# The front of a two-layer decoder: batch 0 projected by itself and first, the other batches between later steps

**Trace summary.** One profiled execution on the slowest core, in us unless ns is written; L12 is line 12 of the kernel. 1 busy time (PEld: TensorE's weight loads), 2 busy tenths in 40 slices (PEclk: granted clock), 3 DMA queues, 4 the chain that ended last, 5 costly groups with the idle time before them and its releaser, 6 DMA issues.

```text
span 431.2 us, 8341 instructions
## 1 busy us (share of the span) xinstructions
PE 367.0 (85%) x3250; PEld 225.3 (52%) x3250; DVE 255.2 (59%) x657; ACT 220.7 (51%) x405; POOL 93.6 (22%) x147
## 2 busy tenths in 40 slices
PE   0886966989998999899989798887878789699997
PEld 0643533647555655655666544544545465346637
DVE  2788766397666635633543585836764654778452
ACT  1497453695766596576517431575565324154120
POOL 3300056403726533070101120200200020010000
PEclk9999778999999999999999996998999978899999
DMA  8300000000002100000013000000000000000000
GB/s 286 137 1 2 0 0 2 1 0 2 2 2 83 70 2 2 2 2 2 2 21 146 0 2 1 2 3 2 3 2 5 0 2 0 0 2 0 26 0 24
DMA packets 4789, 8.99 MB, mean 21 GB/s; under 512 B 400, under 2 KB 3600, under 8 KB 4368
## 3 DMA queue, kind: packets, MB, share of 16 engines
q1 hardware_dynamic: 4752, 8.48, 5.7%
HBM read 7.95 MB, written 0.52 MB: 20 GB/s over the span
## 4 chain that ended last, share of the span: by engine, by line
PE 65%; DVE 17%; ACT 9%; issue 4%; POOL 3%; DMA 2%; SPq 0%; DVEq 0%; ACTq 0%
PE ps L524 5%; PE ps L650 5%; PE ps L499 4%; PE ps L911 4%; PE ps L931 4%; PE ps L662 3%; PE ps L913 3%; DVE regA L1494 3%; PE ps L568 3%; PE ps L487 2%; PE ps L729 2%; DMA cx<-in_ctx 2%; PE ps L673 2%; PE ps L786 2%; ACT regB L1084 2%
## 5 line engine op out<-in xcount | busy, mean ns | idle before, releaser
L1084 ACT ACTIVATE regA<-ps,shift,rnk 128x256 f32<-128x256 f32 x80 | 38.2, 575 | 9.4 <-PE ps L650 9.4
L1635 POOL TENSOR_TENSOR rnk<-ssq,half 128x8 f32<-128x8 f32 x24 | 40.7, 1697 | 2.0
L1494 DVE TENSOR_REDUCE regA<-ps 128x6 f32<-128x768 f32 x32 | 30.3, 954 | 18.0 <-PE ps L797 17.9
L1138 ACT ACTIVATE regA<-ps 128x768 f32<-128x768 f32 x32 | 25.7, 809 | 20.2 <-PE ps L801 20.0
L1620 POOL TENSOR_SCALAR rtmp<-mv 128x2 f32<-128x2 f32 x24 | 6.1, 253 | 135.0 <-DVE mv L1214 134.8
L1182 ACT ACTIVATE regA<-ps 128x512 f32<-128x512 f32 x18 | 10.7, 597 | 37.8 <-PE ps L911 37.8
L962 ACT ACTIVATE regA<-ps 128x256 f32<-128x256 f32 (+2 forms) x44 | 20.9, 503 | 17.6 <-PE ps L826 9.3
L1084 ACT ACTIVATE regB<-ps,shift,rnk 128x256 f32<-128x256 f32 x48 | 23.3, 576 | 2.9 <-PE ps L650 2.8
L477 PE MATMUL ps<-w_k,urow 128*128 128x128 f32 x40 | 8.4, 323 | 14.9 <-DVE urow L1220 14.7
L1595 DVE TENSOR_TENSOR regA<-regA,ps 128x512 f32<-128x512 f32 x18 | 12.4, 687 | 14.7 <-PE ps L913 12.9
L911 PE MATMUL ps<-uT,regB 128*128 128x512 f32 x36 | 21.0, 667 | 0.0
(11 more groups left out here) (296 smaller groups left out, 907.2 us busy)
## 6 DMA issues: line engine op xcount, KB each, us to landing
regB<-in_e SPq DMA_DIRECT2D x1, 1736.0 KB, 6.8
w_x<-in_xw SPq DMA_DIRECT2D x1, 1219.0 KB, 11.3
w_k<-in_k SPq DMA_DIRECT2D x1, 1157.0 KB, 6.7
regA<-in_h SPq DMA_DIRECT2D x1, 544.0 KB, 6.0
w_m<-in_m SPq DMA_DIRECT2D x1, 530.0 KB, 7.5
w_f<-in_f SPq DMA_DIRECT2D x1, 514.5 KB, 9.1
x<-in_x SPq DMA_DIRECT2D x1, 512.0 KB, 4.4
cx<-in_ctx SPq DMA_DIRECT2D x1, 512.0 KB, 8.8
```

What stands on the lines that cost most here:

```text
L1084: last = act.activation(pT[n % XH][:, 2 * v + kt, :], scores[:, kt, :], ACT.Exp, bias=shift[:, 1:2], scale=rnk[:, v, 2 * b + kt, n % XH:n ...
L1138: act.activation(pT1[:, (b - LAG) % 3, g:g + 2, :], two_banks(for_act, first, second)[:, :, 0:3 * P], ACT.Exp, scale=1.0 / 11.3125)\
L1494: vec.tensor_reduce(mx[:, b % 2, i, g:g + 2, :], scores, AX.X, ALU.max).then_inc(vec_free, banks)
L1635: pool.tensor_tensor(rnk[:, s, tile, :], ssq[:, s, tile, :], half[:, 0:XH], ALU.pow).then_inc(rnk_ready, 1)
```

**Timings so far.**

| what | value |
|---|---|
| time, median of 3 runs | 431.84 us (428.33 to 432.22) |
| profiled execution, its own time | 432.98 us |
| its span | 431.2 us |
| PE / DVE / ACT / POOL busy | 367.0 / 255.2 / 220.7 / 93.6 us |
| PE busy from 0 to 11 us | 0.00 us |
| PE busy from 11 to 75 us | 50.09 us, granted clock 0.66 from 40 to 50 us and 0.73 from 60 to 75 us |
| PE busy from 75 to 170 us | 89.53 us of 95, granted clock 0.97 to 1.00 |
| PE busy from 170 to 431 us | 227.35 us of 261 |
| chain that ended last: PE, DVE, ACT, issue, POOL, DMA | 65, 17, 9, 4, 3, 2% |

**Task.**

```python
h = layernorm(x)                                # 4 x 256 x 128
z, xBC, dt = split(h @ in_proj_w)               # 6 chunks of 128 columns, and 4 of dt
xBC = silu(causal_conv_4_taps(xBC) + conv_b)    # 4 chunks
dt = softplus(dt + dt_bias); da = -exp(A_log) * dt
y = scan(xBC, dt, da) + D * xBC[x]              # per batch, here as decay matrices and matmuls
x = x + rmsnorm(y * silu(z)) * norm_w @ out_proj_w
lat = layernorm(layernorm(x))                   # the "gain" of the kernel: two norms in one factor
c = layernorm(ctx)
q = l2norm(lat @ Wq); k, v = split([c; lat] @ Wkv); k = l2norm(k)
x = x + layernorm(softmax(8 q k^T, masked) v @ Wo)
```

**Patch.**

- The constants are two transfers: w_k keeps ident, ones, tri and gmask (768 columns), and w_l, sent last, holds the other 1,545 columns, used from layer 1 on. x comes in two halves, each with a semaphore.
- DVE norms batches 0 and 1 when the first half of x is there; its waits for the context and for w_m come later. PE turns batch 0, batch 1, and projects batch 0 (256 columns) between turns 2 and 3. dt follows the projection of batch 0's four convolved chunks.
- The projections have three groups: batch 0, batch 1, batches 2 and 3. The third lies in the attention of batch 0. Values of tiles 2 to 7 of the context also come later.
- ACT has two added 128x1 exponentials, after the silus of a group.
- The factor of two norms in a row is (v (1 + eps) + eps^2)^-1/2, two POOL operations in place of seven.

```diff
-SPEC_K = [("ident", 128), ("ones", 128), ("tri", 128), ("gmask", 384), ("dft", 768), ("idft", 512), ("keep", 1), ("sixteen", 1),
-          ("jmod", 8), ("bd", 128), ("permute", 128)]
+SPEC_K = [("ident", 128), ("ones", 128), ("tri", 128), ("gmask", 384)]
+SPEC_L = [("dft", 768), ("idft", 512), ("keep", 1), ("sixteen", 1), ("jmod", 8), ("bd", 128), ("permute", 128)]
...
-        ORDER = []
-        for n, c in enumerate((2, 3, 4, 5, 0, 1)):
-            ORDER.append(("in", 0, c))
-            if n == 5:
-                ORDER.append(("cum", 0, 0))
-            if n >= 2:
-                ORDER.append(("silu", 0, n))
-            ORDER.append(("context", n, 0) if n < B else ("value", 0, n - B))
...
-        ORDER += [("in", 1, 2)] + each("head", 0, 0) + [("front", 0, 0), ("in", 1, 3)] + each("turn", 0, 0) + [("grow", 0, 0), ("decay", 0, 0)]
-        ORDER += [("in", 1, 4), ("value", 0, 2), ("back", 0, 0), ("in", 1, 5), ("value", 0, 3), ("out", 0, 0)] + each("sum", 0, 0) + [("gain", 0, 0)]
-        ORDER += [("silu", 1, c) for c in (2, 3, 4, 5)] + [("in", 1, 0), ("value", 0, 4), ("in", 1, 1), ("value", 0, 5), ("front", 1, 0), ("grow", 1, 0)]
-        ORDER += [("rows2", 0, 0), ("latent", 0, 0)] + each("root", 0, 0) + each("head", 2, 0) + each("sum", 2, 0) + each("root", 2, 0)
-        ORDER += each("head", 1, 0) + [("decay", 1, 0)] + each("turn", 1, 0) + each("norm", 2, 0) + each("sum", 1, 0) + each("root", 1, 0)
+        GROUP = [slice(0, 1), slice(1, 2), slice(2, 4)]
+        ORDER = [("turn0", 0, 0), ("turn0", 1, 0), ("in", 0, 2), ("turn0", 2, 0), ("in", 0, 3), ("turn0", 3, 0), ("in", 0, 4), ("in", 0, 5), ("dt", 0, 0)]
+        ORDER += [("ctx_var", b, 0) for b in range(B)] + [("da", 0, 0)] + [("silu", 0, c) for c in (2, 3, 4, 5)]
+        ORDER += [("in", 0, 0), ("ctx_rows", 0, 0), ("ctx_rows", 1, 0), ("cum", 0, 0), ("in", 0, 1), ("exp_table", 0, 0), ("context", 0, 0), ("context", 1, 0)]
+        ORDER += [("front", 0, 0), ("ctx_rows", 2, 0), ("ctx_rows", 3, 0), ("context", 2, 0)] + each("head", 0, 0) + [("grow", 0, 0), ("in", 1, 2), ("decay", 0, 0)]
+        ORDER += [("context", 3, 0), ("value", 0, 0), ("back", 0, 0), ("in", 1, 3), ("value", 0, 1)] + each("turn", 0, 0) + [("in", 1, 4), ("out", 0, 0)]
+        ORDER += each("sum", 0, 0) + [("gain", 0, 0), ("in", 1, 5)] + [("silu", 1, c) for c in (2, 3, 4, 5)] + [("in", 1, 0), ("in", 1, 1), ("exp_table", 1, 0)]
+        ORDER += [("rows2", 0, 0), ("latent", 0, 0)] + each("root", 0, 0) + each("head", 2, 0) + each("sum", 2, 0) + each("root", 2, 0) + [("front", 1, 0), ("grow", 1, 0)]
+        ORDER += each("head", 1, 0) + each("norm", 2, 0) + [("decay", 1, 0)] + each("turn", 1, 0) + each("sum", 1, 0) + each("root", 1, 0)
...
-        LAST = {0: each("head", 0, 1), 1: [("rows2", 1, 0), ("front", 2, 0)] + each("value", 1, 0), 2: [("grow", 2, 0)] + each("turn", 0, 1) + each("sum", 0, 1),
-                3: each("head", 2, 1) + [("decay", 2, 0)] + each("sum", 2, 1) + each("root", 2, 1) + [("value", 0, 6), ("value", 0, 7)],
+        LAST = {0: [("in", 2, 2), ("in", 2, 3)] + each("head", 0, 1), 1: [("in", 2, 4), ("rows2", 1, 0), ("in", 2, 5)] + each("value", 1, 0),
+                2: [("silu", 2, c) for c in (2, 3, 4, 5)] + [("in", 2, 0), ("in", 2, 1)] + each("turn", 0, 1) + each("sum", 0, 1) + [("front", 2, 0), ("grow", 2, 0)],
+                3: each("head", 2, 1) + [("decay", 2, 0)] + each("sum", 2, 1) + each("root", 2, 1) + [("value", 0, 2), ("value", 0, 3)],
...
-            for b in range(B):
-                rows_turn(0, b)
-            pe.wait_ge(m_in, 16)
...
+                elif kind == "in":
+                    if (b, c) == (0, 2):
+                        pe.wait_ge(m_in, 16)
+                    act_has(("uT", 0, GROUP[b].stop - 1))
                     t = vec_bank(("in", b, c)) if c >= 2 else act_bank(("in", b, c))
-                    pe.matmul(t, M["in_w"][:, c * P:(c + 1) * P], uT[0][:, 2 * b:2 * b + 2, :], start=True, stop=True)\
+                    of = GROUP[b]
+                    pe.matmul(t[:, 0:(of.stop - of.start) * S], M["in_w"][:, c * P:(c + 1) * P], uT[0][:, of, :], start=True, stop=True)\
...
+                elif kind == "exp_table":
+                    act.activation(warm, ident[:, 0:1], ACT.Exp)
...
             vec.wait_ge(x_in, 16)
-            for b in range(B):
+            for b in range(2):
                 var(0, b, x)
-            vec.wait_ge(c_in, 16)
-            for b in range(B):
+            vec.wait_ge(x2_in, 16)
+            for b in range(2):
+                var(0, 2 + b, x)
                 rows(0, b, x)
...
-                    after(pool.tensor_scalar(t, v, EPS, None, ALU.add))
-                    after(pool.tensor_tensor(r, t, half[:, 0:2], ALU.pow))
-                    after(pool.tensor_tensor(t, r, r, ALU.mult))
-                    after(pool.tensor_tensor(t, t, v, ALU.mult))
-                    after(pool.tensor_scalar(t, t, EPS, None, ALU.add))
-                    after(pool.tensor_tensor(t, t, half[:, 0:2], ALU.pow))
-                    pool.tensor_tensor(r, r, t, ALU.mult).then_inc(ln_rstd, 1)
+
+                    after(pool.tensor_scalar(t, v, 1.0 + EPS, EPS * EPS, ALU.mult, ALU.add))
+                    pool.tensor_tensor(r, t, half[:, 0:2], ALU.pow).then_inc(ln_rstd, 1)
...
-            for dst, src, done in ((x, "x", x_in), (w_k, "k", k_in), (w_m, "m", m_in), (cx, "ctx", c_in), (w_x, "xw", xw_in),
-                                   (mask8, "mask", mask_in), (w_f, "f", f_in)):
+            sp.dma_start(x[:, 0:4, :], io["x"][:, 0:4, :]).then_inc(x_in, 16)
+            sp.dma_start(x[:, 4:8, :], io["x"][:, 4:8, :]).then_inc(x2_in, 16)
+            for dst, src, done in ((w_k, "k", k_in), (w_m, "m", m_in), (cx, "ctx", c_in), (w_x, "xw", xw_in), (mask8, "mask", mask_in), (w_f, "f", f_in), (w_l, "l", l_in)):
                 sp.dma_start(dst[:], io[src]).then_inc(done, 16)
```

More of the change, by code:

```diff
@@ L122, in decoder @@
         w_m, w_x, w_f = sb("w_m", [P, width(SPEC_M)]), sb("w_x", [P, width(SPEC_X)]), sb("w_f", [P, width(SPEC_F)])
-        w_k = sb("w_k", [P, width(SPEC_K)])
-        M, X0, F, K = columns(w_m, SPEC_M), columns(w_x, SPEC_X), columns(w_f, SPEC_F), columns(w_k, SPEC_K)
+        w_k, w_l = sb("w_k", [P, width(SPEC_K)]), sb("w_l", [P, width(SPEC_L)])
+        M, X0, F, K = columns(w_m, SPEC_M), columns(w_x, SPEC_X), columns(w_f, SPEC_F), columns(w_k, SPEC_K) | columns(w_l, SPEC_L)
         ident = K["ident"]
@@ L208, in decoder @@
         qkc = sb("qkc", [P, 1])
+        warm = sb("warm", [P, 1])
         shift = sb("shift", [P, 2])
@@ L337, in decoder @@
                 8: each("turn", 0, 2) + each("sum", 0, 2) + each("head", 2, 2), 9: each("sum", 2, 2) + each("root", 2, 2) + [("back", 3, 0)],
-                10: each("head", 1, 2) + each("norm", 2, 2), 11: each("turn", 2, 2) + each("turn", 1, 2) + each("sum", 1, 2),
+                10: each("head", 1, 2) + each("norm", 2, 2) + [("value", 0, 4), ("value", 0, 5)], 11: each("turn", 2, 2) + each("turn", 1, 2) + each("sum", 1, 2),
                 12: [("rows2", 3, 0)] + each("root", 0, 2) + each("value", 1, 2), 13: each("root", 1, 2) + [("halves", 0, 0)],
                 14: each("head", 0, 3), 15: each("turn", 0, 3) + each("sum", 0, 3),
-                16: each("head", 2, 3), 17: each("sum", 2, 3) + each("root", 2, 3), 18: each("head", 1, 3) + each("norm", 2, 3),
+                16: each("head", 2, 3), 17: each("sum", 2, 3) + each("root", 2, 3) + [("value", 0, 6), ("value", 0, 7)], 18: each("head", 1, 3) + each("norm", 2, 3),
                 19: each("turn", 2, 3) + each("turn", 1, 3) + each("sum", 1, 3), 20: each("root", 0, 3) + each("value", 1, 3), 21: each("root", 1, 3)}
@@ L681, in _ @@
                     act_has(("cr", "k", B - 1))
+                    pe.wait_ge(l_in, 16)
                     spectrum(b)
@@ L1022, in spread @@
                         act.activation(kst[:, j, p * 512:(p + 1) * 512], pbank(for_act, key), ACT.Identity, bias=K["sixteen"]).then_inc(act_free, 1)
-            for b in range(B):
[L1025 to L1031, removed]
             for kind, b, c in ORDER:
                 h = c
-                if kind == "in" and c >= 2:
+                if kind in ("in", "silu"):
+                    of = slice(GROUP[b].start * S, GROUP[b].stop * S)
+                    size = of.stop - of.start
+                if kind == "turn0":
+                    copy_uT(0, b)
+                elif kind == "dt":
+                    act.activation(ea, M["a_log"], ACT.Exp).then_inc(ea_ready, 1)
+                    act.wait_ge(dt_abs, 1)
+                    after(act.activation(dte, dta, ACT.Exp, scale=-1.0))
+                    act.activation(dtl, dte, ACT.Ln, bias=1.0).then_inc(dt_log, 1)
+                elif kind == "exp_table":
+                    act.activation(warm, ident[:, 0:1], ACT.Exp)
+                elif kind == "in" and c >= 2:
+                    if (b, c) == (0, 2):
+                        act.wait_ge(m_in, 16)
```

(44 more changed lines are left out.)

40 lines of the change are left out of this document (19 added, 21 removed).

**Predicted.** It took the kernel as bound by latency before 75 us and by PE from there up to 170. Gains of 5 + 3 + 1 = 9 us, less 1 us for collisions, gave 8 us: 424 us, range 418 to 430 us.

**Outcome.** Slower: a run takes 2.3% more time than it did.

The changed kernel is slower: 441.95 us median (441.02 to 443.43, 4 runs) against 430.19 us (428.33 to 432.22, 4 runs), a ratio of 1.0231 with a 95% interval of 1.0175 to 1.0287. The span of the profiled execution went from 431.2 to 441.6 us, 10.4 us more. Ratios here compare undisturbed executions of both kernels on one chip, those within 1.5% of their kernel's fastest, so they can differ a little from the ratio of the medians.

What follows compares the result with a forecast made beforehand.

Steps and rivals of the forecast that it cites:

- PE starts about 5 us sooner: Start of the kernel: with the context out of the wait, first rows reach PE near 7 us; a gain of 5 us.
- Less 1 us for new collisions: Whole kernel: 1 us taken off the summed gain of 9 us for new collisions, leaving 8 us.
- The 3.8 and 3.0 us waits shrink, 3 us of them: PE's waits before the scan's matmuls and the latent turn: 3 us of these 6.8 us gained.
- The work only moves, 1 us of it fills idle time: Third projection group and six values, about 10 us of PE, move into the attention; 1 us of 5.5 us idle filled.
- The other side: Batch 0's attention: taps and silus of batches 2 and 3 triple the stalls, 434 us; chance of slower 0.06.

**Why the prediction was wrong.**

It forecast 424 us, 8 us less than before; measured was a ratio of 1.0231, about 10 us more.

**The main cause of the loss.** Two things cost, and only together do they give the loss. The new order of steps in front, which puts batch 0's projections between the turns of x, lost about 9 us there. The projections, convolution and silus of batches 2 and 3, moved from ahead of the attention into its first stretch, cost 5.6 us more than they saved. Three kernels divide the change up. All its other parts, in the old order and without the move, made the kernel 1.05% faster (0.43 to 1.66%), 4.5 us. The move alone, six value matmuls with it, in the old order, made it 1.3% slower (0.46 to 2.15%), 5.6 us. These two together would have been level, and so was the changed kernel once the turns of x were put back ahead of the projections, one line changed: ratio 1.0026 (0.9951 to 1.0101), by the medians of all runs 1.0082, where the changed kernel had 1.0231. So the order was worth about 2%, the larger of the two.

In the trace the loss sits elsewhere than where it arose. The stretch from the first scores of the attention to its first denominators took 21.47 us before and 29.86 us after, 8.4 of the 10.4 us by which the traces differ; with the move alone it took 30.52 us, without the move 22.45. The front is as long as before (76.67 and 76.61 us) although the other parts alone had made it 5.9 us shorter and the move alone 3.9 us: the new order used that up. With the turns put back the attention began at 68.72 us. Each of these is one trace, and four traces with the same instructions in front differed by up to 3.3 us, so the parts are divided by the ratios above and not by these points.

**"PE starts about 5 us sooner": right, and lost on the way.** PE's first turn went from 11.87 to 7.13 us and the first projection from 18.12 to 8.64, where 8.5 was forecast. With all parts but the new order and the move, the attention started 5.9 us sooner. In the changed kernel nothing of it arrived. The lead over the kernel before was 9.5 us at the first projection, 3.8 us at batch 0's first transposes (33.82 to 30.02), and minus 2.7 us at the scan's matmuls (43.69 to 46.39). The prediction took a lead at the first projection for a lead of the chain.

**"Less 1 us for new collisions": a step that failed.** They cost about 9 us. Each engine works its own list in order. DVE's normed rows of batches 2 and 3 stood behind batch 0's taps; PE waited 8.3 us for normed rows, the third piece of it for rows of the context, and 2.9 us once the turns were put back. ACT's decay exponential stood behind the squares of two heads of the context, and the decay's product behind batch 1's taps. With batch 0's steps put ahead there, the attention started 4.6 us sooner and the ratio was 1.0119 (1.0041 to 1.0196).

**"The 3.8 and 3.0 us waits shrink, 3 us of them": wrong.** They became 4.5 and 4.6 us, the longest of each. The cheaper norm factor did save what it was said to: POOL's chain went from 2.96 us (54.55 to 57.51) to 0.98 us. But with the other parts alone, in the old order, PE still waited 3.01 us, because DVE had batch 1's decay matrices to work through before it came to the norm. The term was read from the engine that makes the factor and not from the queue that uses it.

**"The work only moves, 1 us of it fills idle time": the other step that failed.** It treated the move as neutral, by PE's work alone; the move cost 5.6 us. It isn't neutral at either end. In front, PE's work was not what set the length: PE idled 24.9 of the 76.67 us, and with 7.2 us of its work taken out by itself, the front became 3.9 us shorter (one trace). In the attention, the move brought not only 5.3 us of PE's work but also 8.55 us of ACT's (four first taps, six silus, two table loads of 1.28 us), where ACT was busy 18.17 of 21.47 us already, and 8.8 us of DVE's. PE's share doesn't do it by itself: with the six projections cut to an eighth, the stretch went from 29.86 to 29.40 us. ACT's silus and table loads without the rest were worth some 1.6 us, with a spell at half of PE's clock taken off, in one run, and DVE's taps without the rest, in one run, nothing that can be seen. What lies on the chain is the moved work as a whole: PE's projections up to 88.6 us, ACT's table load and silus up to 95.8, batch 2's decay matrices on DVE up to 100.1, and behind them, in in-order queues, the steps that the next heads need. Which pair of shares carries the length stays open. The values were no great cost: with four of the six back in front, the later attention lost 1.15 us.

Term by term, the forecast was 5 + 3 us of gain from the other parts, 1 us from the move and 1 us lost to collisions. Measured by the ratios, it was 4.5 us of gain, 5.6 us of loss and about 9 us of loss: together 10 us. The 9 us are an estimate from what the first two leave of the 2.31%. (The constants taken out from ahead of w_m are 1,546 columns, not 1,545; nothing hangs on it.)

**The other side was seen, and priced at 0.06.** The prediction named it: taps and silus on DVE and ACT inside batch 0's attention delay the rest, with 434 us. That mechanism was right, and the move alone measured 5.6 us of loss, more than the 2 us of the 434. The larger part, the order of the front, stood only in the 1 us for collisions. The prediction weighed the attention by PE alone, busy 89.53 of 95 us there; ACT's share of the first stretch, 85%, stands in none of its terms.

**What to carry to other kernels.**

Before work is moved out of a stretch, ask whether its engine sets that stretch's length; in this front, bound by a chain, about half of what was taken out came back as idle time. Price the move at the place where it goes by all engines and by its own chain, function table loads included, since an in-order queue makes its waits everybody's. A lead at the first instruction is worth only what is left of it at the last link, so after reordering, read the start of each link of the critical batch beside the old one. And where a change has several parts, time each of them alone: here a gain of 4.5 us was hidden in a loss of 10.

**What the runs showed of the hardware.**

A table load was 1.28 us long, and the silu behind it began 0.01 us after its end (92.34 + 1.28, then 93.63), with 0.02 us idle ahead of the load. The Trainium skill (ScalarE: Activation LUTs, "What ACT_TABLE_LOAD costs") gives about 1283 ns for the load and 1380 ns more for a drain at each switch; the trace agrees with the first and shows nothing of the second here.

PE's clock moved more than the changes did in places. Four kernels with the same instructions ahead of the attention (the changed one, and those with PE's, ACT's or DVE's share cut inside it) had their first scores at 76.61, 76.74, 73.48 and 75.15 us in one trace each. And the kernel with the cut projections took 209.2 us from the last denominators to the end where the changed one took 215.3, for the same instructions. In one stretch of it, the changed kernel and then that one:

```profile
300.00:340.00 40.00, 33.71 (x630) 18.96 (x621) 24.53 (x59) 21.95 (x38) 3.90 (x7) 0.84 0.01 2
```

```profile
299.70:339.70 40.00, 32.94 (x660) 19.31 (x656) 25.90 (x63) 22.82 (x40) 3.90 (x7) 0.97 0.01 3
```

The granted clock is 0.84 of full speed in one and 0.97 in the other, so the same instructions met fewer spells at half clock. The ten runs of the kernel with the cut projections show the same: six with a mean granted clock of 0.957 or 0.961 took 435.1 to 437.1 us, four with 0.949 or 0.950 took 440.9 to 441.7. The changed kernel, at 0.946 to 0.953, took 441.0 to 443.4. So most of that kernel's gain goes with the clock. Why its clock was higher is open: the shift in time and other data are both possible. The changed kernel's loss does not go with the clock: at 0.950 it took 441.9 and 443.4 us, and the kernel before, in ten runs at 0.948 or 0.949, 432.0 to 433.2 us. A difference of 3 us in the start, or of 6 us in the end, between two single traces is thus not evidence of a cause by itself, while the stretch to the first denominators repeated to 0.01 us (29.86, 29.85, 29.85) wherever the clock was full.
